# A four-layer sequence kernel: a projection tile moved ahead of the masked sums, a rearranged lead-in, and identity products in TensorE's pauses

**Profile.** One profiled execution on the slowest core, in us unless ns is written; L12 is line 12 of the kernel. 1 busy time (PEld: TensorE's weight loads), 2 busy tenths in 40 slices (PEclk: granted clock), 3 DMA queues, 4 the chain that ended last, 5 costly groups with the idle time before them and its releaser, 6 DMA issues. The chain is left out here.

```text
span 745.5 us, 14163 instructions; the slowest of 8 cores (735.1 to 745.5 us)
## 1 busy us (share of the span) xinstructions
PE 610.5 (82%) x5218; PEld 482.4 (65%) x5218; DVE 523.8 (70%) x1101; ACT 384.0 (52%) x664; POOL 331.3 (44%) x301
## 2 busy tenths in 40 slices
PE   5878899999999989989874399986995857498994
PEld 4766566667676667666553288875884745377883
DVE  2766898579984888766773688754997667536556
ACT  3586577777767777676540244423683402142220
POOL 3654866655666555567782310001452416212231
PEclk9999999999999999999996599998996889579998
DMA  8200100000000000031000600005241000000000
GB/s 245 88 13 15 34 12 14 6 12 13 14 11 14 7 14 12 14 126 28 15 18 1 186 1 1 1 1 161 86 128 31 1 2 0 7 0 1 1 1 28
DMA packets 32324, 25.47 MB, mean 34 GB/s; under 512 B 16264, under 2 KB 27972, under 8 KB 32256
## 3 DMA queue, kind: packets, MB, share of 16 engines
q1 hardware_dynamic: 30640, 22.97, 10.7%
q10 hardware_dynamic: 1616, 1.61, 0.7%
HBM read 23.24 MB, written 1.31 MB: 33 GB/s over the span
## 5 line engine op out<-in xcount | busy, mean ns | idle before, releaser
L785 POOL TENSOR_TENSOR mix_decay<-mix_decay,mix_cb 128x512 f32<-128x512 f32 x128 | 161.0, 1283 | 30.6 <-ACT mix_decay L630 16.2
L867 DVE SCALAR_TENSOR_TENSOR mix_xbc<-mix_ps_proj,keep_small,mix_xbc 128x512 f32<-128x512 f32 x144 | 107.9, 751 | 13.7 <-ACT mix_xbc L660 9.7
L630 ACT ACTIVATE mix_decay<-mix_ps_decay 128x1024 f32<-128x1024 f32 x64 | 65.7, 1026 | 48.0 <-PE mix_ps_decay L486 47.0
L949 DVE TENSOR_TENSOR mix_state<-mix_state,mix_sums 64x256 f32<-64x256 f32 x64 | 54.2, 847 | 17.6 <-PE mix_ps_off L505 16.6
L74 PE MATMUL mix_ps_proj<-keep_x_hi,keep_w_hi 128*128 128x512 f32 x120 | 56.1, 467 | 7.8 <-DVE keep_w_lo L820 4.3
L660 ACT ACTIVATE mix_xbc<-mix_ps_proj,keep_small 128x512 f32<-128x512 f32 x48 | 37.4, 779 | 31.2 <-PE mix_ps_proj L76 31.0
L76 PE MATMUL mix_ps_proj<-keep_x_hi,keep_w_lo 128*128 128x512 f32 x120 | 50.3, 419 | 0.0
L359 PE MATMUL mix_ps_misc<-mix_decay,mix_x_blocks 128*32 128x128 f32 x1024 | 42.3, 284 | 9.2 <-POOL mix_decay L785 7.0
L75 PE MATMUL mix_ps_proj<-keep_x_lo,keep_w_hi 128*128 128x512 f32 x120 | 49.7, 414 | 0.0
L2124 POOL TENSOR_TENSOR moe_h_lo<-moe_h,moe_h_hi 128x512 fp32r<-128x512 f32 (+1 forms) x20 | 22.3, 1124 | 59.9 <-ACT moe_h_hi L2100 59.9
L964 DVE TENSOR_TENSOR mix_y<-mix_y,mix_ps_diag 64x128 f32<-64x128 f32 x128 | 36.3, 284 | 17.0 <-PE mix_ps_diag L470 13.9
(11 more groups left out here) (430 smaller groups left out, 1862.4 us busy)
## 6 DMA issues: line engine op xcount, KB each, us to landing
sum_gu_raw<-w_gate_up SPq DMA_DIRECT2D x8, 512.0 KB, 4.0
keep_mov<-parts_scratch SPq DMA_DIRECT2D x192, 4.0 KB
all_u<-x_groups SPq DMA_DIRECT2D x4, 512.0 KB, 10.4
mix_xbc<-w_proj SPq DMA_DIRECT2D x4, 512.0 KB, 11.5
mix_x_res<-x SPq DMA_DIRECT2D x16, 128.0 KB, 2.1
sum_d_raw<-w_down SPq DMA_DIRECT2D x8, 256.0 KB, 4.3
keep_stat<-parts_scratch SPq DMA_DIRECT2D x96, 8.0 KB
mix_xbc<-w1T SPq DMA_DIRECT2D x1, 768.0 KB, 6.5
```

Source lines behind the costliest of these rows:

```text
L630: nc.scalar.activation(decay[:, m % 2], ps_decay[:], ACT.Exp).then_inc(exp_done, 1)
L785: mm = nc.gpsimd.tensor_tensor(d4[:, t], d4[:, t], cb[:, sc % 2, g:g + 1, :].broadcast_to([P, 8, Q]), ALU.mult)
L867: mm = nc.vector.scalar_tensor_tensor(to, ps_proj[:, tile % 2], conv_w[:, j, 3 - d:4 - d], to, ALU.mult, ALU.add)
L949: nc.vector.tensor_tensor(st, st, el.broadcast_to([64, 4, 8, HP]), ALU.mult).then_inc(state_ready, 1)
```

**Timings so far.**

| | us |
|---|---|
| median of 3 runs | 751.4 (750.87 to 757.09) |
| the profiled execution | 747.28 |
| its span, slowest core (cores: 735.1 to 745.5) | 745.5 |
| TensorE busy | 610.5 (82%) |
| VectorE busy | 523.8 (70%) |
| ScalarE busy | 384.0 (52%) |
| GpSimd busy | 331.3 (44%) |
| 200 to 320 us: TensorE, VectorE, ScalarE, GpSimd busy | 110.24, 91.11, 88.66, 68.40 |
| 80 to 200 us: VectorE busy | 98.45 |
| lead-in: ScalarE copies two step sums (L575) | at 59.35 and 59.83, 0.58 each |
| lead-in: ScalarE loads a table for the first decay exponential (L630) | at 60.43, 1.28 |
| longest waits of TensorE behind the mixer: feed-forward's first product for `x_lo`; experts' first transposes for `xn` | 7.4; 6.5 |

**Computes.**

```python
xBCzA = einsum('bld,ed->ble', x, in_proj_w)            # 256 -> 1536 + 512 + 64
xBC, z, A_log = split(xBCzA)
xBC = silu(causal_conv4(xBC) + bias)                    # depthwise, 4 taps
x, B, C = split(xBC)                                    # 64 heads of 8; 8 groups of 64
dt = softplus(A_log)
# scan over chunks, dA = -dt: within a chunk
Y_diag = einsum('bcshn,bczhn,bhcsz,bczhp->bcshp', C, B, exp(segsum(dA)), X)
# between chunks
Y_off  = einsum('bcshn,bchpn,bhcs->bcshp', C, states, exp(cumsum(dA)))
out = ((Y_diag + Y_off + D * x / dt) * silu(z)) @ out_proj_w.T
x = layernorm(x + out)
x = layernorm(x + ffn(x))          # ternary weights: w3(sigmoid(w1 x) * (w2 x))
x = layernorm(x + attention(x))    # linear attention, with coarse and fine memories
x = layernorm(x + experts(x))      # router, top 2 of 16 experts, one shared expert
```

**Modification.**

- The tile's loop becomes a function, `make_tiles`. In unit s = 0 of a chunk that has a chunk behind it, it is called before the wait for `stage_read` and the masked sums; elsewhere it stays where it was.
- The lead-in: step sums 1 and 2 come at n = -6 and -5 and go to `ps_diag` and `ps_misc` instead of the decay's bank; their high parts are copied on VectorE at n = -4 and -2, not on ScalarE; the first chunk's `x_blocks` are also copied on VectorE; the first unit's decay product and its exponential stand at n = -4; logs, signs, the weights' halves and the splits stand at other n (not all shown).
- `keep_busy` puts products of the identity with itself, whose result nobody reads, into TensorE's program: 20 before the feed-forward's loop, 8 and four times 3 in the summary pass, 12 and 17 in the causal pass, 24 in the memory pass, 9 and 5 in the experts. The experts take the identity that the attention has in SBUF.

```diff
@@ -74,6 +74,12 @@
     nc.tensor.matmul(out, l_hi, r_hi, start=first, stop=False)
     nc.tensor.matmul(out, l_hi, r_lo, start=False, stop=False)
     return nc.tensor.matmul(out, l_lo, r_hi, start=False, stop=last)
+
+
+def keep_busy(nc, out, ident, count):
+
+    for _ in range(count):
+        nc.tensor.matmul(out, ident[:], ident[:], start=True, stop=True)


 class Chain:
@@ -198,7 +204,7 @@
         spare = (b_tok[:], x_dec[:].rearrange("p h e -> p (h e)"))
         e = [spare[g // 2][:, (g % 2) * W:(g % 2 + 1) * W] for g in range(TILES)]
         a_log = ps_decay
-        step_sums = (ps_diag, ps_decay[:, 0], ps_decay[:, 1], ps_diag)
+        step_sums = (ps_diag, ps_diag, ps_misc, ps_diag)
         by_chunk = lambda t: t.rearrange("p (c h) -> p c h", c=C4)

         WEIGHT = KD * FT * P
@@ -234,7 +240,7 @@
         def silus_of(n):

             if n < 0:
-                return {-7: (0, 2), -6: (2, 5), -5: (5, 8), -4: (8, 12)}.get(n, (0, 0))
+                return {-8: (0, 2), -7: (2, 4), -6: (4, 7), -5: (7, 9), -4: (9, 12)}.get(n, (0, 0))
             tile = n + AHEAD - 5
             return (tile, tile + 4) if tile % 4 == 0 and tile < UNITS else (0, 0)
@@ -333,13 +339,16 @@
                     pe.wait_ge(final, finished((c + 1) // 4, 4))
                     if c < 0:
                         pe.wait_ge(rows_in, 32)
-                        pe.wait_ge(gate_read, 4)
+                        pe.wait_ge(gate_read, 3)
                     wait(pe, state_ready, 8 * (c + 1))
                     for k in range(4):
                         mm = nc.tensor.transpose(ps_turn[:, k * P:(k + 1) * P], xbc[:, k, t0:t0 + P], ident[:])
                     mm.then_inc(xt_done, 1)
-                if s == 0:
-                    next_decay(i, m)
+                if n == -4:
+                    pe.wait_ge(signs_ready, TILES)
+                    decays(0)
+                if s == 0 and 0 <= n < UNITS - 2:
+                    decays(n + 2)
                 if inside(i, 4, q, CHUNKS):

                     pe.wait_ge(g_ready, n + 1)
@@ -367,6 +376,7 @@
                     grp = (c + 1) // 4
                     sl = (q + 1) % 2
                     if s == 0 and inside(i, 4, q, CHUNKS):
+                        make_tiles(n)
                         pe.wait_ge(stage_read, n + 1)
                         wait(pe, cb_ready, 2 * (c + 1))
                         masked_sums(c + 1)
@@ -375,6 +385,8 @@
                         wait(pe, gated, c)
                         wait(pe, state_ready, 8 * (c + 1))
                         pe.wait_ge(reset_ready, 1)
+                        if c < 0:
+                            pe.wait_ge(gate_read, 4)
                         from_state(t0, 0)
                         pe.wait_ge(btok_ready, c + 2)
                         to_state(0)
@@ -382,48 +394,33 @@
                         pe.wait_ge(state_ready, 8 * (c + 1) + 4)
                         from_state(t0, 1)
                         to_state(1)
-                if s > 0:
-                    next_decay(i, m)
+                if s > 0 and -1 <= n < UNITS - 2:
+                    decays(n + 2)
                 if inside(i, 4, q + 1, CHUNKS) and s in (1, 2):

                     t0 = in_ring(c + 1)
                     if inside(i, 4, q, CHUNKS):
                         pe.wait_ge(stage_read, n + 1)
                     if s == 1:
+                        if c < 0:
+                            pe.wait_ge(rest_ready, 3)
                         pe.wait_ge(final, finished((c + 1) // 4, 12))
                         pe.wait_ge(sums_ready, c + 2)
                     if s == 2:
                         pe.wait_ge(cb_ready, 2 * c + 3)
                     scores(t0, s - 1)
-                for tile in tiles_at(n):
-                    g, j = tile // 16, tile % 16
...
+                if not (s == 0 and inside(i, 4, q, CHUNKS) and inside(i, 4, q + 1, CHUNKS)):
+                    make_tiles(n)
                 if n == -15:
                     pe.wait_ge(masks_in, 16)
                     sum_steps(0)
+                if n == -14:
                     masked_sums(0)
-                if n in (-15, -13, -12):
-                    logs({-15: 1, -13: 2, -12: 3}[n])
-                if n == -4:
+                if n in (-13, -12, -11):
+                    logs(n + 14)
+                if n == -6:
                     sum_steps(1)
+                if n == -5:
                     sum_steps(2)
                 if n == -3:
                     sum_steps(3)
@@ -470,22 +467,42 @@
                         mm = nc.tensor.transpose(ps_diag[:, col:col + P], turned_y[:, m % 2, t], ident[:])
                     mm.then_inc(diag_done, 1)

-            def next_decay(i, m):
-
-                n, s = 16 * i + m, m % 4
...
+            def make_tiles(n):
+
+                for tile in tiles_at(n):
+                    g, j = tile // 16, tile % 16
+                    if j == 0:
+                        pe.wait_ge(x_lo_ready, g + 1)
+                    if g == 0 and j % 4 == 0:
+                        pe.wait_ge(w_lo_ready, j // 4 + 1)
+
+                    if CONV <= tile < 16:
...
+                        mm = product3(nc, to_proj, w_hi[:, k, cols], w_lo[:, k, cols],
+                                      x_hi[:, g % 2, k, :], x_lo[:, g % 2, k, :], k == 0, k == KD - 1)
+                    mm.then_inc(proj_done, 1)
+
+            def decays(unit):
+
+                k, odd = unit // 2 % 2, unit % 2
+                if not odd:
+                    pe.wait_ge(parts_in[k], 144 * (unit // 4 + 1))
+
+                wait(pe, exp_done, unit)
...

             def scores(t0, odd):
@@ -535,10 +552,10 @@

             def sum_steps(g):
                 pe.wait_ge(dt_ready, g + 1)
-                if g in (1, 2):
-                    pe.wait_ge(signs_ready, g + 2)
-                if g == 3:
-                    pe.wait_ge(rest_ready, 1)
+                if g in (1, 3):
+                    pe.wait_ge(rest_ready, (g + 1) // 2)
+                if g == 2:
+                    pe.wait_ge(sums_ready, 1)
                 for c in range(C4):
                     mm = nc.tensor.matmul(step_sums[g][0:H, c * P:(c + 1) * P], dt[:, C4 * g + c, :], sum_masks[:, 0, :],
                                           start=True, stop=True)
@@ -586,6 +601,11 @@
             def w_out_high():
                 act.wait_ge(wo_in, 16)
                 nc.scalar.activation(wo_hi[:].rearrange("p (j k) c -> p j k c", j=2), wo_raw, ACT.Copy).then_inc(wo_hi_ready, 1)
+
+            def exp_decay(unit):
+                act.wait_ge(decay_done, unit + 1)
+                wait(act, stage_done, unit - 1)
+                nc.scalar.activation(decay[:, unit % 2], ps_decay[:], ACT.Exp).then_inc(exp_done, 1)

             def exp_sums(c):
                 act.wait_ge(sums_done, c + 1)
@@ -622,12 +642,9 @@
                             nc.scalar.activation(x_blocks[rows, sl, :, blk, :],
                                                  ps_turn[rows].rearrange("t (h p) -> t h p", p=HP), ACT.Copy)\
                                 .then_inc(blocks_ready, 1)
-                        if c >= 0:
-                            exp_sums(c + 1)
-                if inside(i, 16, m + 2, UNITS):
-                    act.wait_ge(decay_done, n + 3)
-                    wait(act, stage_done, n + 1)
-                    nc.scalar.activation(decay[:, m % 2], ps_decay[:], ACT.Exp).then_inc(exp_done, 1)
+                        exp_sums(c + 1)
+                if -1 <= n < UNITS - 2:
+                    exp_decay(n + 2)
                 if inside(i, 4, q + 1, CHUNKS):
                     sl = (q + 1) % 2
                     if s in (1, 2):
@@ -688,11 +705,6 @@
                 if n == -8:
                     for g in range(1, TILES):
                         log_one_plus(g)
-                if n == -3:
-                    high(1)
-                    high(2)
-                if n == -2:
-                    high(3)
                 if n == -1:
                     w_out_high()
                 if n % 16 == 2 and 2 <= n // 16 + 2 < TILES:
@@ -710,6 +722,8 @@
                         act.wait_ge(gate_read, 4 * g + j - CONV + 1)
                         half = gate[:, g % 2, j - CONV]
                     nc.scalar.activation(half, half, ACT.Silu).then_inc(final, 1)
+                if n == -4:
+                    exp_decay(0)

             run(act, body)
@@ -819,6 +831,12 @@
             v.wait_ge(w_hi_ready, 1)
             nc.vector.tensor_tensor(w_lo[:, :, 0:512], w_raw[:, 0], w_hi[:, :, 0:512].bitcast(F32), ALU.subtract).then_inc(w_lo_ready, 1)

+            def high_of_sums(g):
+                v.wait_ge(step_sum_done, g + 1)
+                if g == 2:
+                    v.wait_ge(x_lo_ready, 2)
+                nc.vector.tensor_copy(parts[g][:, :, 0, :], step_sums[g][0:H].rearrange("h (c s) -> h c s", c=C4)).then_inc(high_ready, 1)
+
             def rest_of_sums(g):
                 v.wait_ge(high_ready, g + 1)
```

(98 more changed lines are left out.)

**Forecast.** The prediction took TensorE to bound the kernel where the change acts, busy about 110 of every 120 us in the mixer. Its terms gave 751.4 - 10 - 3 - 6 = 732 us, 8 in 10 between 720 and 746.

**Outcome.** Change in run time: -1.1%.

| | before | after |
|---|---|---|
| ratio of the times, 95% interval | | 0.9888 [0.9853, 0.9923] |
| median of 20 runs each, us | 757.52 | 746.36 |
| span of the profiled execution, slowest core | 745.5 | 742.3 |
| spans of its eight cores | 735.1 to 745.5 | 724.8 to 742.3 |
| TensorE busy, of it | 610.5 | 635.2 |

What follows compares the result with a forecast made beforehand.

Steps and rivals of the forecast that it cites:

- The moved tile, forecast 10 us: Mixer: the projection tile put into TensorE's wait before the masked sums saves 0.85 us in each of 12 chunks, 10 us.
- Plus some of the clock: Mixer: beyond at most 12 x 1.56 = 19 us from filling the wait, some gain from TensorE's clock; no separate size.
- The lead-in, forecast 3 us: Lead-in: two step-sum copies leave ScalarE, so the first decay exponential and its table load no longer wait behind them; about 3 us.
- The identity products, forecast 6 us: Behind the mixer: full clock would shrink four slow stretches by 19 us; a third of it counted, 6 us.
- The way to slower: Half the identity products outlast their pauses, 15 us, while VectorE swallows the mixer's gain: about 766 us; slower given 0.05.

**Why the prediction was wrong: right on two terms, wrong on the largest.**

The main cause of the measured outcome, 1.1% instead of 2.6%, is that the largest of the three forecast terms came to nothing. TensorE's wait was filled with the projection tile, but in chunks at full clock the loop goes by ScalarE there: its next copy of the turned y starts 4.62 us after the first whether the tile stands ahead or behind, and ScalarE has no pause up to it. In the other chunks the stretch at 1.2 GHz mostly came later instead of going. With the tile put back alone the kernel ran at 0.9867 [0.9836, 0.9899] of the time before, the whole change at 0.9888 [0.9853, 0.9923]: without the move it was no slower.

- **The moved tile, forecast 10 us: wrong.** The step that failed was to take 0.85 us from each of 12 chunks, read from one chunk in which ScalarE's next copy of the turned y had waited 1.06 us for TensorE, and to count that wait in every chunk. In that chunk the matmuls behind TensorE's wait ran at 1.2 GHz (0.63 us each), so that TensorE came 5.1 us after the first copy to the next masked product. Of 80 chunks (ten on each of eight cores) 41 had no such stretch. In these TensorE came to that product at 3.5 us, and the copy behind it had no idle time before it at all, as ScalarE was still at work: the copy of x_blocks (1.20 us), a table load (1.28), the exponential of the sums (0.38), the decay exponential (1.02) and the eviction of the tile. Such chunks took 21.50 us with the tile behind the sums and 21.42 with it ahead. TensorE's 1.5 us wait per chunk came back as four smaller ones; the total in 245 us was 21.7 before and 20.8 after.
- **The test of it.** With ScalarE's copy of x_blocks cut to a corner, which takes about 1 us from its work, the tile's place was worth 13.4 us over twelve chunks (262.4 behind, 249.0 ahead), and the time ratio went from 0.9853 to 0.9645. With the full copy it was worth 264.8 - 263.4 = 1.4 us. The next copy of the turned y then started at 4.26 us with the tile behind, 0.48 us of it idle time in which ScalarE waited for TensorE, and at 3.58 with the tile ahead, with none.
- **"Plus some of the clock", as the forecast had it: half right.** Stretches of 3.4 us at 1.2 GHz became fewer in the mixer (39 chunks of 80 before, 24 after) but did not go, and one came to cost more: chunks with a stretch took 22.66 us before and 23.04 after. Before, the stretches started 0.8 to 2.4 us after ScalarE's copy, on the tile behind the old wait. After, 21 of 24 start 5.1 to 6.1 us after it, behind the new waits. In the kernel with the shortened copy and the tile ahead, where the old wait is gone and the one before the masked product is 0.2 us, 3 of 80 remained.
- **The rest of the mixer: not foreseen.** With the tile in its new place the last chunks were longer on some cores: 74.2 us in the mean against 72.5 before the change and 72.7 with the tile put back; on two cores it was 79 us, with a stretch of 20 us at 1.2 GHz. Without identity products it was the same: 76.0 us with the tile ahead, 79 on four cores, against 72.6 with the tile behind. So what the move saves in twelve chunks it loses here. Why the clock stays low there on some cores and not on others was not tested.
- **The lead-in, forecast 3 us: right, a little small.** ScalarE no longer copies the two step sums and makes the first decay exponential earlier, at 52.51 us instead of behind a table load at 60.43. The lead-in became 4.2 us shorter, and alone it gave 0.9933 [0.9904, 0.9961], 5.0 us. Which of its edits gives how much was not tested.
- **The identity products, forecast 6 us: right in size, but not everywhere.** Without them the changed kernel ran at 0.9955 [0.9931, 0.9978]: they are worth 0.67%, 5.0 us. All of it comes behind the feed-forward: 242.1 us without, 236.8 with; with the tile put back 242.3 without, 235.0 with. There the cores stood at 1.2 GHz for 77 and 76 us in the mean without the products, for 30 us with them. The 20 in front of the feed-forward gave nothing: to its last product it was 94.9 and 97.2 us in the two kernels without them, 96.2 and 95.9 in the two with them (tile ahead and tile behind of each). On the slowest core TensorE's wait there fell from 7.4 to 2.5 us, but what ends it is VectorE's `x_lo`, as before.
- **The way to slower, identity products that outlast their pauses, didn't occur:** TensorE's busy time rose from 610.5 to 635.2 us and the time still fell.

The measured 1.12% splits into 0.67% for the lead-in and 0.67% for the identity products, less 0.22% for the tile's place (0.9933 for the lead-in alone, 0.9955 with the tile ahead). That sum closes by the way it is made. What supports it is that the identity products come out at 0.67% with the tile ahead and at 0.66% with it behind (0.9933 and 0.9867). The 0.22% is within the intervals, so "nothing" is what is shown of the tile, not a loss.

In the profiled execution after the change, the granted clock of cores 0 and 1 was 0.81 from about 510 to 670 us (apart from short stretches at 0.50), between the two usual levels; their neighbours on the die, cores 2 and 3, did not show it. Those two cores took 245.4 and 244.3 us behind the feed-forward, the other six 231.8 to 235.2. With the same identity products and only the tile put back, no core of the profiled execution showed that level, so these products need not bring it about, and what did is open. The page "TensorE: Matmul & The Clock Gate" of the Trainium skill, Part 1, tells of a limiter that takes a die to 13/16 of the clock when three of its cores run dense matmuls. The level agrees with this trace (13/16 is 0.81), its reach does not: two cores of four had it.

**What to carry to other kernels.**

Before filling one engine's wait, follow the engines that release its next two or three steps, from the same starting mark, with and without the wait. If the engine that reads the next product has no pause in which it could read it sooner, the filled wait comes back further on; here the gain needed both the tile's move and 1 us less on ScalarE, and each alone gave 1.4 and 2.4 us of the 15.8 that both gave over twelve chunks. And do not price a move from one period of a loop: sort the periods by TensorE's clock first (here 21.5 and 22.7 us), and read the chain in both kinds.

**What the runs showed of the hardware.**

- Eight cores with the same program differ, and mostly in step with TensorE's clock: after the change core 3 took 724.8 us at a mean clock of 0.960, core 1 739.6 us at 0.909 and core 4 742.3 us at 0.927, and the mixer's last chunks 71.8 us on four cores and 78.7 and 78.8 on two. The slowest core sets the time, so one profiled execution can mislead: from the one before to the one after, the mean span of the cores fell by 6.9 us (742.1 to 735.2), the slowest only by 3.2, while the ratio of many runs gives 8.4.
- A table load of ScalarE took 1.28 us, and the next operation started at once (load at 132.49, exponential of the sums at 133.79). The Trainium skill, "ScalarE: Activation LUTs", What ACT_TABLE_LOAD costs, puts a switch at 1.28 us for the load and 1.38 us for a drain. Here the copy ahead of the load ended at 132.47, so that no drain is to be seen; the measured 1.28 us decides.
